# Expert stage of a routed feed-forward kernel: 142 slots of two 128-row tiles with experts of their own, in place of 156 slots of one 256-row tile

## What was changed

A slot is now two tiles of 128 rows, each with its own pair of experts, and there are (256 + 28) / 2 = 142 slots. Layer 1 does each tile by itself, so its matmuls have 128 columns instead of 256 and there are 48 instead of 24. The layer-1 bias and the norm's offset are folded into the weights of the last channel, which the rows hold as 1, so that one GELU instruction takes a whole bank pair (1024 columns) instead of four with 256. The layer-2 bias is a matmul over all 128 rows of the array instead of over 2. There are 4 buffers for rows, and 4 for results, instead of 6 and 3; a slot's rows come by two transfers. The table goes from SBUF to SBUF instead of by way of DRAM, and the writes of the pad rows are half as large and shared among three engines. The weights of layer 1 are scaled by matmuls in place of ScalarE.

```diff
-TILE = 256
-HALVES = TILE // P
+TILE = P
+HALVES = 2
-SLOTS = TOKENS // TILE + NP
-UNROLL = 6
-OUT_SLOTS = 3
+SLOTS = (TOKENS // TILE + NP) // HALVES
+UNROLL = 4
...
             sp.wait_ge(count_steps, PAD_STEPS)
-            write_pads(sp, range(0, NP, 2))
+            write_pads(sp, range(0, NP, 3)[:PADS_BEFORE], pads_written)
             sp.wait_ge(table_steps, 1)
-            sp.dma_start(table_dram, table_cols[0:ROUNDS, :]).then_inc(table_stored, 16)
-            sp.wait_ge(table_stored, 16)
-            sp.dma_start(table[:], table_dram.rearrange("r v -> (r v)").rearrange("(a n) -> a n", a=1)).then_inc(table_in, 16)
+            sp.dma_start(table[:].rearrange("a (r v) -> a r v", v=ENTRY), table_cols[0:ROUNDS, :]).then_inc(table_in, 16)
+            write_pads(sp, range(0, NP, 3)[PADS_BEFORE:], pads_written)
...
-            def tile_rows(i, s):
-                start = sp.value_load(table[0:1, bass.ds(i * ENTRY + (GROUPS + s), 1)], min_val=0, max_val=ROWS - TILE)
-                wait(sp, returned[s % OUT_SLOTS], given_back(i - 1, s + OUT_SLOTS))
-                sp.dma_start(row_in[s], rows_dram[bass.ds(start, TILE), :].rearrange("(a p) c -> p a c", p=P)
-                             ).then_inc(row_loaded[s], 16)
+            def slot_rows(i, s):
+                if not (isinstance(i, int) and i == 0):
+                    sp.wait_ge(returned[s], i * (HALVES * 16))
+                for n in range(HALVES):
+                    start = sp.value_load(table[0:1, bass.ds(i * ENTRY + (UNROLL + HALVES * s + n), 1)],
+                                          min_val=0, max_val=ROWS - TILE)
+                    sp.dma_start(row_in[s][:, n, :], rows_dram[bass.ds(start, TILE), :]).then_inc(row_loaded[s], 16)
...
+            def fold_weights():
+                pe.wait_ge(w_in, 2 * FC * 16)
+                pe.wait_ge(prep_dve, 8)
+                pe.wait_ge(gate_ready, 4)
                 for e in range(E):
+                    wait(pe, prep_act, e - 1)
+                    o = z[:, e % 2, :].rearrange("p (c h) -> p c h", c=FC)
+                    pe.matmul(o, fold_w[:, e * P:(e + 1) * P], w1f[:, :, e, :], start=True, stop=False)
+                    pe.matmul(z[:, e % 2, :], bias_row[:, e * P:(e + 1) * P], stage_b1, start=False, stop=True).then_inc(prep_pe, 1)
...
             def layer1(i, s, offsets):
-                for m, off in enumerate(offsets):
+                for m in range(2):
                     wait(pe, gelu_ready, upto(i, s, 2, m - 1))
-                    for c in range(FC):
-                        o = hidden(m, c)
+                    for n in range(HALVES):
+                        off = offsets[n][m]
+                        xhn, xln = (a[r][:, n * P:(n + 1) * P] for a in (xh, xl))
+                        for c in range(FC):
+                            o = hidden(m, n, c)
...
             def layer2(i, s, offsets):
-                pe.wait_ge(split_lo, upto(i, s, 2, 2))
-                for m, off in enumerate(offsets):
+                for m in range(2):
+                    pe.wait_ge(split_lo, upto(i, s, 2, m + 1))
...
-            def round_of_tiles(i, first=False, last=False):
-                for s in range(UNROLL):
-                    if s % GROUP == 0:
-                        before, *group = experts_of(i, s // GROUP)
-                    if not (last and s == UNROLL - 1):
+            def round_of_tiles(i, slots=UNROLL, first=False, last=False):
+                for s in range(slots):
+                    before, now = experts_of(i, s)
+                    if not (last and s == slots - 1):
                         turn_tile(i, s + 1)
-                    layer1(i, s, group[s % GROUP])
+                    layer1(i, s, now)
                     if not (first and s == 0):
                         layer2(i, s - 1, before)
...
             def gelu(i, s):
                 for m in range(2):
                     act.wait_ge(h_ready, upto(i, s, 2, m + 1))
                     wait(act, split_lo, upto(i, s, 2, m - 1))
-                    e = act.snap(experts[m])
-                    for c in range(FC):
-                        a = nc.scalar.activation(h32[m][:, c * TILE:(c + 1) * TILE], hidden(m, c),
-                                                 ACT.Gelu, bias=b1p[c][:, bass.ds(e, 1)], scale=1.0 / WSCALE)
-                    a.then_inc(gelu_ready, 1)
+                    nc.scalar.activation(h32[m], hidden_all(m), ACT.Gelu, scale=1.0 / WSCALE).then_inc(gelu_ready, 1)
```

More of the change, by code:

```diff
@@ L50 @@
 ROWS = EMPTY_ROW + TILE
-SLOTS = TOKENS // TILE + NP
-UNROLL = 6
-OUT_SLOTS = 3
+SLOTS = (TOKENS // TILE + NP) // HALVES
+UNROLL = 4
 OUT_BUFS = 4
[L55 to L61, removed]
+ROUNDS = -(-SLOTS // UNROLL)
+TAIL = SLOTS - (ROUNDS - 1) * UNROLL
+WINDOW = 2 * HALVES
+COLS = HALVES * (UNROLL + 1)
+ENTRY = UNROLL + UNROLL * HALVES
+assert TOKENS // TILE + NP == SLOTS * HALVES and 0 < TAIL < UNROLL and ROUNDS <= P and ROWS < 2 ** 24
 assert P * (E * E) ** WINDOW <= 2 ** 31 and (E * E) ** WINDOW <= 2 ** 24
@@ L69 @@
 LEAD = 3
+PADS_BEFORE = 4
+POOL_PADS = range(2, NP, 3)
 def constants():
@@ L86, in constants @@
         "padshift": row(np.where(sign > 0, 0, 1 - TILE)),
-        "slot": UNROLL * p[:, None] + (GROUP * np.arange(GROUPS)[:, None] + np.arange(-1, GROUP)[None, :]).reshape(1, COLS),
+        "slot": UNROLL * HALVES * p[:, None] + np.arange(-HALVES, UNROLL * HALVES)[None, :],
         "bin": row(np.arange(NP + 1)),
@@ L91, in constants @@
         "experts": row([a * E + b for a, b in PAIRS] + [1]),
-        "packing": row(P * (E * E) ** (np.arange(COLS) % WINDOW)),
+        "packing": row(P * (E * E) ** (np.arange(COLS) % HALVES)),
         "ownblock": np.where(p[:, None] < NB * HID, p[:, None] // HID == np.arange(NB)[None, :], p[:, None] == NB * HID),
@@ L96, in constants @@
         "lowrow": np.where(p == 0, 0.0, -1.0)[:, None],
+        "fold": np.where(p[None, :] == P - 1, 0.0, np.eye(P) - (p[:, None] == P - 1)),
+        "biasrow": np.kron(np.eye(P)[:, 0:E], (p == P - 1)[None, :] * WSCALE),
     }
@@ L161, in bass_metaformer_conv_moe @@
                               for name in ("w1h", "w1l", "w2h", "w2l"))
[L162 to L165, removed]
+        b2hl = sb("b2hl", [P, E * C], F16)
+        ones_hl = sb("ones_hl", [P, P], F16)
+        cst = sb("cst", [P, at["fold"][0]])
         table = sb("table", [1, ROUNDS * ENTRY], I32)
@@ L229, in bass_metaformer_conv_moe @@
         tab_f = take(ENTRY)
+        tab_w = take(UNROLL + 1)
         assert top[0] <= gate_at + HW
@@ L234, in bass_metaformer_conv_moe @@
         row_in = [take(HALVES * ROW).rearrange("p (a c) -> p a c", a=HALVES) for _ in range(UNROLL)]
[L235 to L240, removed]
+        expert_out = [take(HALVES * C).rearrange("p (a c) -> p a c", a=HALVES) for _ in range(UNROLL)]
+        xh = [take(TILE).bitcast(F16) for _ in range(2)]
+        xl = [take(TILE).bitcast(F16) for _ in range(2)]
+        h32 = [take(HALVES * FF) for _ in range(2)]
+        hh = [[take(HALVES * FF // 2).bitcast(F16) for _ in range(2)] for _ in range(2)]
+        hl = [[take(HALVES * FF // 2).bitcast(F16) for _ in range(2)] for _ in range(2)]
         top[0] = 0
@@ L249, in bass_metaformer_conv_moe @@
         w1f, w2f = (raw[:, n * E * FF:(n + 1) * E * FF].rearrange("p (c e h) -> p c e h", c=FC, e=E) for n in range(2))
+        spare = residual[:, IMAGES // 2 * HW:]
+        fold, bias_row = spare[:, 0:P], spare[0:E, P:P + E * P]
+        fold_w = spare[:, 2 * HW:3 * HW]
+        stage_b1 = spare[0:E, 3 * HW:3 * HW + FF]
         top[0] = stage_at
-        stage_gb, stage_b1, stage_cw2 = take(C)[0:2 * E, :], take(P)[0:E * FC, :], take(P)
+        stage_gb, stage_cw2 = take(C)[0:2 * E, :], take(P)
         cw2_in = take(HID)
@@ L280, in bass_metaformer_conv_moe @@
         y_ready, first_weighted, tile_out = sem("y_ready"), sem("first_weighted"), sem("tile_out")
-        returned = [sem(f"returned{s}") for s in range(OUT_SLOTS)]
+        returned = [sem(f"returned{s}") for s in range(UNROLL)]
         y_loaded = [sem(f"y_loaded{q}") for q in range(OUT_BUFS)]
@@ L300, in bass_metaformer_conv_moe, with hidden, hidden_all @@
         rank = banks[:, 7, R0:R0 + (NB + 1) * NP].rearrange("p (k n) -> p k n", n=NP)
-        def hidden(m, c):
-            return banks[:, 2 * m + c // 2, (c % 2) * TILE:(c % 2 + 1) * TILE]
+        def hidden(m, n, c):
+            return banks[:, 2 * m + n, c * P:(c + 1) * P]
+        def hidden_all(m):
+            return banks[:, 2 * m:2 * m + 2, :].rearrange("p b n -> p (b n)")
         def result(s, half, m):
@@ L337, in first, with write_pads @@
             return isinstance(g, int) and g + d == 0
-        def write_pads(engine, bins):
+        def write_pads(engine, bins, written):
             for n in bins:
                 start = engine.value_load(pad_rows[0:1, n:n + 1], min_val=0, max_val=ROWS - TILE)
[L343 to L349, removed]
```

(153 more changed lines are left out.)

77 lines of the change are left out of this document (26 added, 51 removed).

## The computation

```python
x = x + conv_gate(ln_c(x))                      # gate: mean over channels, 1 -> 8 -> 128, sigmoid
t = to_tokens(x)                                # 32768 x 128
xn = layernorm(layernorm(t))
logits = layernorm(t) @ Wr + br                 # 8 experts
top_p, top_idx = top_k(softmax(logits), 2)
weights = top_p / top_p.sum(-1)
h = gelu((xn * ln_g[e] + ln_b[e]) @ W1[e] + b1[e])   # 128 -> 512
y = h @ W2[e] + b2[e]                                # 512 -> 128
t = t + weights[:, 0] * y[top_idx[:, 0]] + weights[:, 1] * y[top_idx[:, 1]]
```

## The kernel as it stood

| | before |
|---|---|
| median of 3 runs | 1673.3 us |
| span of the profiled execution | 1669.9 us |
| TensorE busy | 1380.2 us, 83% |
| VectorE busy | 1243.4 us, 74% |
| ScalarE busy | 937.2 us, 56% |
| GpSimd busy | 631.3 us, 38% |
| first rows of stage two turned | at 588 us |
| TensorE busy from 680 to 1560 us | 879 of 880 us, granted clock 1.00 |
| TensorE busy from 30 to 680 us | 434 of 650 us, granted clock 0.65 |
| chain that ended last | PE 70%, DVE 12%, issue 5%, ACT 5%, DMA 5% |

### One profiled run, no edit

How to read it: one execution, slowest core, us unless ns; L and a number is a source line. 1 busy time by engine, 2 the same in 40 slices (tenths; PEclk the granted TensorE clock), 3 DMA queues, 4 the chain that set the end, 5 groups by cost and what they waited for, 6 DMA issues and landing times.

```text
span 1669.9 us, 50819 instructions
## 1 busy us (share of the span) xinstructions
PE 1380.2 (83%) x13963; PEld 1154.4 (69%) x13964; DVE 1243.4 (74%) x3713; ACT 937.2 (56%) x2479; POOL 631.3 (38%) x644
## 2 busy tenths in 40 slices
PE   4636667666765189999999999999999999999655
PEld 3435445444443178888888888888888888888544
DVE  5798999999898367777777777777777777777443
ACT  1925555555554056666666666666666666666333
POOL 0275555555555323333333333333333333333200
PEclk9656666656656589999999999999999999999855
DMA  5222332233222511111111111111111111110399
GB/s 162 78 66 89 111 114 97 97 111 106 101 98 77 117 44 44 40 40 41 43 41 41 41 40 41 43 41 41 43 40 39 41 41 41 40 27 21 111 358 337
DMA packets 125087, 131.22 MB, mean 79 GB/s; under 512 B 16014, under 2 KB 104391, under 8 KB 125053
## 3 DMA queue, kind: packets, MB, share of 16 engines
q1 hardware_dynamic: 90141, 73.79, 15.3%
q0 software_dynamic: 18176, 34.14, 6.4%
q10 hardware_dynamic: 16736, 22.87, 4.1%
HBM read 59.16 MB, written 58.45 MB: 70 GB/s over the span
## 4 chain that ended last, share of the span: by engine, by line
PE 70%; DVE 12%; issue 5%; ACT 5%; DMA 5%; SPq 1%; DVEq 1%; POOL 0%; ACTq 0%; POOLq 0%
PE banks L548 9%; PE banks L531 8%; PE banks L551 8%; PE banks L549 8%; PE banks L533 8%; PE banks L532 8%; PE banks L486 4%; PE banks L554 4%; DMA arena<-expert_out 4%; PE banks L520 3%; PE banks L504 3%; DVE arena L753 2%; ACT arena L648 2%; PE banks L590 1%; PE banks L477 1%
## 5 line engine op out<-in xcount | busy, mean ns | idle before, releaser
L1155 POOL DMA_INDIRECT expert_out<-arena x312 | 337.2, 1081 | 662.0 <-DVE arena L756 610.6
L699 ACT ACTIVATE arena<-banks,b1p 128x256 f32<-128x256 f32 x1248 | 471.9, 489 | 143.1 <-PE banks L533 142.5
L548 PE MATMUL banks<-w2h,arena 128*128 x2496 | 414.4, 220 | 1.7 <-DVE arena L753 1.7
L549 PE MATMUL banks<-w2h,arena 128*128 x2496 | 412.7, 219 | 0.0
L753 DVE TENSOR_TENSOR arena<-arena 128x1024 f16<-128x1024 f32 (+2 forms) x352 | 396.5, 1126 | 11.9
L1076 DVE CAST arena<-arena 128x1024 f16<-128x1024 f32 x312 | 215.4, 690 | 243.8 <-ACT arena L699 243.8
L1134 POOL DMA_INDIRECT sorted_rows<-arena,pos x256 | 261.8, 1023 | 264.7 <-DVE arena L981 133.8
L551 PE MATMUL banks<-w2l,arena 128*128 x2496 | 343.1, 219 | 0.0
L531 PE MATMUL banks<-arena,w1h 128*128 128x256 f16 x1248 | 341.5, 274 | 0.8 <-ACT arena L699 0.6
L532 PE MATMUL banks<-arena,w1h 128*128 128x256 f16 x1248 | 341.3, 273 | 0.0
L533 PE MATMUL banks<-arena,w1l 128*128 128x256 f16 x1248 | 341.3, 273 | 0.0
(11 more groups left out here) (131 smaller groups left out, 1857.3 us busy)
## 6 DMA issues: line engine op xcount, KB each, us to landing
arena<-sorted_rows SPq DMA_DIRECT2D x156, 132.0 KB, 2.2
arena<-in_x SPq DMA_DIRECT2D x32, 512.0 KB
residual<-arena SPq DMA_DIRECT2D x32, 512.0 KB, 3.0
arena<-expert_out SPq DMA_DIRECT2D x32, 512.0 KB, 8.2
out<-arena ACTq DMA_DIRECT2D x32, 512.0 KB, 6.2
expert_out<-arena POOLq DMA_INDIRECT x312
residual<-in_L_ffn_W ACTq DMA_DIRECT2D x8, 512.0 KB, 9.2
sorted_rows<-arena,pos POOLq DMA_INDIRECT x256
```

Source lines behind the costliest of these rows:

```text
L548: pe.matmul(result(s, n, m), a[n], hi, start=m == c == n == 0, stop=False, skip_group_check=True)
L549: pe.matmul(result(s, n, m), b[n], hi, start=False, stop=False, skip_group_check=True)
L699: a = nc.scalar.activation(h32[m][:, c * TILE:(c + 1) * TILE], hidden(m, c), ACT.Gelu, bias=b1p[c][:, bass.ds(e, 1)], scale=1.0 / WSCALE)
L1155: pool.indirect_dma_start(tokens_dram[:, :], bass.IndirectOffsetOnAxis(ap=row_in[s][:, n, TOKEN:TOKEN + 1].bitcast(U32), axis=0), expert_o ...
```

## Timing with the edit

The edit cost 30.6% of the run time.

The change made the kernel slower: 2183.4 us in place of 1673.1 us (medians of 4 runs each, 2181.53 to 2184.69 after the change), a ratio of 1.306 with a 95% interval of 1.304 to 1.308. The forecast was 1868 us, at most 1970 us.

A forecast was written before the change was run, and what follows sets the result against it. The prediction took the refill of the 4 row buffers in stage two to bind: 1673 us before, plus 197 for slots, minus 9 for table and pads, plus 7 for folding weights, gives 1868 us, between 1770 and 1970 us.

The forecast's parts named there:

- TensorE's own work would shrink, to about 5.8 us a slot: Stage two: cheaper layer 2 with bias, layer 1 columns kept, leaves TensorE about 5.8 us a slot, 142 slots 825 us.
- The refill of 4 row buffers binds, 8.2 us a slot: Stage two: scatter, reload and landing of rows take 16.4 us for two slots, TensorE idle for 2.4; 142 slots 1164 us.
- the same sum: Stage two: row-refill time counted until rows land, needed two slots on; for the kernel before with 4 buffers, 7.5 us a slot.
- the ring of 4: Stage two: the 4 row buffers, reused in turn, whose refill was to hold a slot at 8.2 us.
- A TensorE that idles could be granted a lower clock: Stage two: waiting might lower TensorE's clock; no size given, only a longer upper side of the range.
- The table's way and the pads save 9 us, folding the weights costs 7: Ahead of stage two: table past DRAM and fewer sync-engine pads save about 9 us; weight folding gives some 7 back.
- The way to the other side: Stage two: scatter and refill return sooner, TensorE stays full at 5.8 us a slot, about 1529 us; faster had chance 0.13.

## Looking back

### Why the prediction was wrong

The kernel got slower, as forecast, but by 510 us and not by 195. The main cause of the outcome is TensorE's register work in stage two. With two tiles of their own experts in a slot, every weight address is computed once per tile in place of once for both: 89 register instructions a slot in place of 43. In the traces they start 0.113 us apart in the median, so 89 need about 10.1 us, more than the 5.8 us of the matmuls; a slot takes 10.25 us in place of 6.19. With one address used for both tiles and 6 row buffers the slot took 5.82 us and the kernel 1545 us; with 6 row buffers alone, and experts by tile, 10.18 us and 2170 us. Between these two the number and the sizes of the matmuls are the same; their order is not, but with fixed addresses and the order of the changed kernel a slot took 5.78 us.

- **"TensorE's own work would shrink, to about 5.8 us a slot." This step failed.** It counted the columns of the matmuls and nothing of what the sequencer does between them. The number itself was right for the matmuls: with fixed expert addresses and 6 buffers a slot took 5.78 us. But with the addresses of each tile the same engine needed 10.2 us. The diff showed it, since the address expressions moved inside the loop over tiles and the unpacking of experts from every third slot to every slot. The Trainium skill, in "TensorE: Matmul & The Clock Gate", section "Wait — 56ns, not 53.3ns?", gives 55.6 ns for back-to-back matmuls of 128 columns at full clock; the trace agrees with 0.055 us inside a group of three, and after the change such groups start 0.225 us apart and not 0.166.
- **"The refill of 4 row buffers binds, 8.2 us a slot." The mechanism is right, but hidden in this kernel.** The kernel before, with 4 buffers in place of 6, took 1930 us in place of 1669, 7.91 us a slot where the same sum says 7.5. The changed kernel with fixed expert addresses waited for rows ahead of every second slot, 4.4 us each time, so 2.2 us a slot where the forecast had 2.4. It took 8.97 us where 8.2 was forecast; its own work took 6.8 us a slot in place of 5.8, at a granted clock of 0.88. In the changed kernel itself the register work is longer still, and 6 buffers give back only 13 us, from one run. The two costs don't add, the longer one counts. Taking away the register work alone leaves 1986 us, taking away the ring of 4 alone leaves 2170 us, both together 1542 us.
- **"A TensorE that idles could be granted a lower clock." Not in the changed kernel.** Its granted clock was 1.00 from 700 to 2050 us. With fixed addresses and 4 buffers, where TensorE waited for rows 4.4 us ahead of every second slot, it was 0.88 between 700 and 1200 us.
- **"The table's way and the pads save 9 us, folding the weights costs 7." Both terms stood without a working, and the second was far too small.** The fold stands as 32 us of matmuls in the first image, ahead of all else, and puts the images behind it 25 to 26 us back. The way from the last router matmuls to the first turn of stage two got 6 us shorter. Stage two starts 20 us later and not 2 us earlier.
- **The way to the other side (1529 us: rows in time and 5.8 us a slot) needed both costs gone.** The kernel with fixed addresses and 6 buffers, at 1542 us, is that case.

What stays open: the sum of register instructions times 0.113 us is an estimate from the traces, and only kernels with 3 or 4, 46 and 89 of them a slot (on 102 matmuls) were run. Where between 46 and 89 the slot starts to grow was not measured; by the estimate it is near 5.8/0.113 = 51. With shared addresses the order of the matmuls changed too, six to each pair of addresses in place of three. A kernel with 6 buffers and own experts by tile, but fewer address computations, was not tried.

### What to carry to other kernels

Where a weight or data address comes from a register, count the register instructions, not only columns, and set their time (here 0.113 us each) against that of the matmuls: halving the tile and keeping the total work doubled the address work here, and it shows only when it no longer fits behind the matmuls. "Issue" as the end of TensorE's idle time, with gaps at every change of address, is how a profile shows it. And a ring of buffers is judged by the whole way of one buffer (result, write back, wait, refill) against the number of slots between, since it may be hidden by one cost and come up when that one is mended.

### What the runs showed of the hardware that was not expected

- A register instruction of TensorE's sequencer lasts 0.032 us in the trace, but the next one starts 0.113 us after it in the median (before the change, after it, and with shared addresses). 46 of them beside 102 matmuls cost nothing that shows (5.82 us a slot against 5.78 with 3 or 4), and 43 more cost 4.4 us (10.18), or 0.10 us each.
- A weight load with each matmul does not slow 128-column matmuls: with full-height operands all the way, 102 pairs took 5.8 us. The Trainium skill, "TensorE: Matmul & The Clock Gate", section "Back-to-back issue gap", gives about 81 ns per matmul for such a stream; here it was 5.82/102 = 57 ns, so the measurement decides.
- In the kernel before, the bias over 2 rows of the array had 0.1 us of gap before and behind each pair. Over all 128 rows, with shared addresses, the pair starts 0.06 us behind the matmul ahead of it and the next one 0.11 us later, with no gap. Whether the rows or the register work beside them make the difference was not separated.
